# Inverse row sums turned and spread by DMA, three banks for turned halves, values in batches of four key tiles

## The edit

The chunk's row sums get an inverse of 32 columns (eight used); VectorE turns it in blocks of 32 x 32, SyncE stores it to DRAM in four pieces and loads it back spread over 32 partitions per head. GpSimd's spread, TensorE's turning of it and ScalarE's taking of it are gone. The freed half of the output bank and the second output bank are used otherwise: the turned halves rotate over three banks, the output has one. The values run as four key tiles at every fourth tile. ScalarE makes the high copies of tiles 2, 3, 6 and 7 of eight. VectorE takes the negated maximum before the high copy, and divides at tile 2 instead of 4. GpSimd's bias work waits for tile counts of its own.

```diff
 INVERT_AT = 3
-DIVIDE_AT = 4
+DIVIDE_AT = 2
 TRAIL = 3
-SCALAR_COPIES = (0, 2, 4)
+SCALAR_COPIES = (2, 3, 6, 7)
 FIRST_BIAS = 2
 AHEAD = 3
+T_BANKS = 3
+V_BATCH = 4
 LATE = 2
...
         self.o = nc.dram_tensor("attended_t", [SLOTS, P, CHUNK], F32).ap()
+        self.inverses = nc.dram_tensor("inverse_sums", [GROUPS * CHUNKS, HG * QT, P], F32).ap()
         self.flags = nc.dram_tensor("maybe_zero_rows", [P, TILES], F32).ap()
...
         probs = m.sb("probs", [P, 2, HG, NT, CHUNK])
-        row_sums = m.sb("row_sums", [P, 2, QT, HG])
-        inverse = m.sb("inverse", [P, 2, QT, HG])
+        row_sums = m.sb("row_sums", [P, 2, HG, QT])
+        inverse = m.sb("inverse", [P, 2, HD])
+        inverse_t = m.sb("inverse_t", [P, 2, HD])
         divisor = m.sb("divisor", [P, 2, CHUNK])
-        inverse_wide = m.sb("inverse_wide", [P, 2, QT, HG, HD])
         out_t = m.sb("out_t", [P, 2, CHUNK])
         s_ps = m.ps("s_ps", [P, 2, N])
-        t_ps = m.ps("t_ps", [P, 2, HALF])
-        o_ps = m.ps("o_ps", [P, 2, HALF])
+        t_ps = m.ps("t_ps", [P, T_BANKS, HALF])
+        o_ps = m.ps("o_ps", [P, HALF])
...
         inverted = m.sem("inverted")
-        spread = m.sem("spread")
-        taken = m.sem("taken")
+        inverse_turned = m.sem("inverse_turned")
+        inverse_stored = m.sem("inverse_stored")
+        divisor_loaded = m.sem("divisor_loaded")
+        cleared = m.sem("cleared")
         out_ready = m.sem("out_ready")
...
         LAST_CHUNK = GROUPS * CHUNKS
+        BLOCKS = P // HD
...
             return engine_copy(probs[:, t // CT % 2, t // QT % HG, keys, t % QT * P:(t % QT + 1) * P],
-                               t_ps[:, half].rearrange("p (k n) -> p k n", k=NT // 2))
+                               t_ps[:, (2 * n + half) % T_BANKS].rearrange("p (k n) -> p k n", k=NT // 2))
...
                 sp.dma_start(scratch.o[d + LATE], out_t[:, d % 2]).then_inc(out_stored[d % 2], 16)
...
+            def store_inverse(d):
...
+                sp.wait_ge(inverse_turned, d + 1)
+                for a in range(BLOCKS):
+                    sp.dma_start(scratch.inverses[d, :, a * HD:(a + 1) * HD], inverse_t[a * HD:a * HD + HG * QT, d % 2]).then_inc(inverse_stored, 16)
...
+            def load_divisor(d):
+                sp.wait_ge(inverse_stored, 16 * BLOCKS * (d + 1))
+                for j in range(HG):
+                    sp.dma_start(divisor[j * HD:(j + 1) * HD, d % 2].rearrange("p (u n) -> p u n", u=QT),
+                                 scratch.inverses[d, j * QT:(j + 1) * QT].partition_broadcast(HD)).then_inc(divisor_loaded, 16)
...
                 for j in range(HG):
-                    if j == HG // 2 and cc >= 2:
-                        store(cc - 2)
                     if c == CHUNKS - 1 and r + 1 < GROUPS:
...
                         load_qk(r + 1, j)
+                    if j == 0 and cc >= 2:
+                        store(cc - 2)
+                    if j == 1 and cc:
+                        store_inverse(cc - 1)
+                    if j == 2 and cc:
+                        load_divisor(cc - 1)
                 if c == 0 and r % KD == 1 and b < B - 1:
...
                     load_v(r + 1)
-            for d in range(LAST_CHUNK - 2, LAST_CHUNK):
-                store(d)
+            store(LAST_CHUNK - 2)
+            store_inverse(LAST_CHUNK - 1)
+            load_divisor(LAST_CHUNK - 1)
+            store(LAST_CHUNK - 1)
             for i in range(2):
...
         def _(pool):
-            def spread_inverse(d):
-                pool.wait_ge(inverted, d + 1)
-                if d >= 2:
-                    pool.wait_ge(pv_done, d - 1)
-                nc.gpsimd.tensor_copy(inverse_wide[:, d % 2], inverse[:, d % 2].unsqueeze(3).broadcast_to([P, QT, HG, HD])).then_inc(spread, 1)
...
             def make_bias(b, q):
...
                 pool.sem_clear(sem)
+            nc.gpsimd.memset(inverse[:], 0.0).then_inc(cleared, 1)
             if layer == 0:
...
                 pool.wait_ge(first_ready, FIRST_BIAS)
-            for cc in range(LAST_CHUNK + 1):
-                r, c = cc // CHUNKS, cc % CHUNKS
-                b, turn = cc // (KD * CHUNKS), cc % (KD * CHUNKS)
-                if layer == 0 and b < B:
-                    if cc < CHUNKS - 1:
-                        for u in range(QT):
-                            make_bias(0, (cc + 1) * QT + u)
-                    elif b + 1 < B and turn >= CHUNKS and turn < CHUNKS + NT:
-                        make_bias(b + 1, turn - CHUNKS)
-                if cc:
-                    spread_inverse(cc - 1)
+                for q in range(FIRST_BIAS, NT):
+                    make_bias(0, q)
+                for b in range(1, B):
...
+                    for q in range(NT):
+                        pool.wait_ge(negated, ((b - 1) * KD + 1) * TILES + q * CT)
+                        make_bias(b, q)
...
                 nc.scalar.activation(rows[:, n % 4], rows[:, n % 4], ACT.Exp, bias=neg_max[:, n // TILES % 2, t:t + 1], scale=-1.0,
-                                     accum_out=row_sums[:, n // CT % 2, n % QT, n // QT % HG:n // QT % HG + 1]).then_inc(exp_done, 1)
...
-            def take(d):
-                act.wait_ge(pv_done, d + 1)
-                if d >= 2:
-                    act.wait_ge(out_ready, d - 1)
-                nc.scalar.activation(divisor[:, d % 2], o_ps[:, d % 2, CHUNK:], ACT.Copy).then_inc(taken, 1)
+                                     accum_out=row_sums[:, n // CT % 2, n // QT % HG, n % QT:n % QT + 1]).then_inc(exp_done, 1)
...
                     copy(nc.scalar.copy, n, 1).then_inc(high_copied_s, 1)
-                if n % CT == 0 and cc >= 2:
-                    take(cc - 2)
-            for d in range(LAST_CHUNK - 2, LAST_CHUNK):
-                take(d)
...
                 dve.wait_ge(exp_done, (d + 1) * CT)
-                nc.vector.reciprocal(inverse[:, d % 2], row_sums[:, d % 2]).then_inc(inverted, 1)
+                nc.vector.reciprocal(inverse[:, d % 2, 0:HG * QT], row_sums[:, d % 2].rearrange("p j u -> p (j u)")).then_inc(inverted, 1)
+                dve.wait_ge(inverted, d + 1)
+                nc.vector.transpose(inverse_t[:, d % 2], inverse[:, d % 2]).then_inc(inverse_turned, 1)
...
             def divide(d):
-                dve.wait_ge(taken, d + 1)
+                dve.wait_ge(pv_done, d + 1)
+                dve.wait_ge(divisor_loaded, 16 * HG * (d + 1))
                 if d >= 2:
                     dve.wait_ge(out_stored[d % 2], 16 * (d // 2))
-                nc.vector.tensor_tensor(out_t[:, d % 2], o_ps[:, d % 2, 0:CHUNK], divisor[:, d % 2], ALU.mult).then_inc(out_ready, 1)
+                nc.vector.tensor_tensor(out_t[:, d % 2], o_ps[:, 0:CHUNK], divisor[:, d % 2], ALU.mult).then_inc(out_ready, 1)
...
+            dve.wait_ge(cleared, 1)
             if layer == 1:
...
             for x in range(LAST + TRAIL):
+                if x < LAST:
+                    negate(x)
                 if x >= TRAIL:
                     copy_high(x - TRAIL)
-                if x < LAST:
-                    negate(x)
                 cc = x // CT
...
                 flag(GROUPS - 1)
+            divide(LAST_CHUNK - 2)
             invert(LAST_CHUNK - 1)
-            for d in range(LAST_CHUNK - 2, LAST_CHUNK):
-                divide(d)
+            divide(LAST_CHUNK - 1)
...
                 for half, turned in ((0, low_turned), (1, high_turned)):
-                    if n and half == 0:
...
+                    if n >= 2 and half == 0:
+                        wait_high(pe, n - 1)
+                    if n and half == 1:
                         pe.wait_ge(low_copied, n)
-                    if n and half == 1:
-                        wait_high(pe, n)
                     for k in range(NT // 2):
-                        last = nc.tensor.transpose(t_ps[:, half, k * P:(k + 1) * P], rows[:, n % 4, half * HALF + k * P:half * HALF + (k + 1) * P], ident[:])
+                        last = nc.tensor.transpose(t_ps[:, (2 * n + half) % T_BANKS, k * P:(k + 1) * P], rows[:, n % 4, half * HALF + k * P:half * HALF + (k + 1) * P], ident[:])
                     last.then_inc(turned, 1)
...
                     wait_high(pe, (d + 1) * CT)
-                    if d >= 2:
-                        pe.wait_ge(out_ready, d - 1)
+                    if d:
+                        pe.wait_ge(out_ready, d)
                     if d % CHUNKS == 0:
...
                 for j in range(HG):
-                    nc.tensor.matmul(o_ps[j * HD:(j + 1) * HD, d % 2, 0:CHUNK], v[:, r % 2, kt, j * HD:(j + 1) * HD],
-                                     probs[:, d % 2, j, kt], start=(kt == 0), stop=(kt == NT - 1), skip_group_check=True)
...
-            def turn_inverse(d):
-                pe.wait_ge(spread, d + 1)
-                for u in range(QT):
-                    last = nc.tensor.transpose(o_ps[:, d % 2, CHUNK + u * P:CHUNK + (u + 1) * P],
```

(16 more changed lines are left out.)

## What the kernel has to compute

```python
def _layernorm(x, axis=-1, eps=1e-05):
    m = jnp.mean(x, axis=axis, keepdims=True)
    v = jnp.var(x, axis=axis, keepdims=True)
    return (x - m) / jnp.sqrt(v + eps)
...
    # layer 0: B, N, D, H = (8, 1024, 384, 12), HD = 32
        scores = jnp.einsum('bhqd,bhkd->bhqk', q, k) / jnp.sqrt(jnp.asarray(HD, input_graph.dtype))
        adj_e = adj[:, None, :, :]
        scores = scores + beta * adj_e
        scores = jnp.where(adj_e > 0, scores, jnp.asarray(-9000000000000000.0, scores.dtype))
        probs = jax.nn.softmax(scores, axis=-1)
        out = jnp.einsum('bhqk,bhkd->bhqd', probs, v)
...
    # layer 1
        a = jnp.einsum('bnhd,bmhd->bhnm', q, k) * SCALE + encoding_bias[:, None, :, :]
        pad_mask = jnp.all(a == 0, axis=-1)
        a = jnp.where(pad_mask[..., None], -jnp.inf, a)
        a = jax.nn.softmax(a, axis=-1)
        a = jnp.nan_to_num(a)
        o = jnp.einsum('bhnm,bmhd->bnhd', a, v).reshape(B, N, HIDDEN)
        return o @ Wo.T + bo
    h = jnp.maximum(_layernorm(x, axis=-1), 0.0)
    x = x + _L0_gnn_ref(h, adj, ...)
    h = jnp.maximum(_layernorm(x, axis=-1), 0.0)
    x = x + _L1_gnn_ref(h, adj, ...)
    return x
```

## The kernel as it stood

| quantity | value |
|---|---|
| device time, median of 3 (range) | 4130.3 us (4128.89 to 4135.14) |
| profiled execution, its time / its span | 4131.11 us / 4129.6 us |
| mean granted TensorE clock | 0.976 of full speed |
| busy share of the span: PE, PEld, DVE, ACT, POOL | 95%, 70%, 74%, 76%, 19% |
| 3000 to 3100 us (attention, layer 1): PE, DVE, ACT busy | 100.00, 80.69, 93.77 us |
| chunks (spreads by GpSimd) in 2500 to 3900 us | 87 |
| turns (L695), whole span | 12288, 1647.5 us busy |
| scores (L683), whole span | 3072, 1113.6 us busy |
| values (L708), whole span | 12288 records, 821.1 us busy |

### Profiler output for the unedited kernel

How to read it: one execution, slowest core, us unless ns; L and a number is a source line. 1 busy time by engine, 2 the same in 40 slices (tenths; PEclk the granted TensorE clock), 3 DMA queues, 4 the chain that set the end, 5 groups by cost and what they waited for, 6 DMA issues and landing times. The chain is left out here.

```text
span 4129.6 us, 86188 instructions
## 1 busy us (share of the span) xinstructions
PE 3924.2 (95%) x32136; PEld 2884.9 (70%) x32136; DVE 3038.9 (74%) x5554; ACT 3136.0 (76%) x5776; POOL 790.3 (19%) x481
## 2 busy tenths in 40 slices
PE   7996999999999999999699979999999999999968
PEld 6885666666666666666488866667666676676658
DVE  5664677877777878787566668788888888878755
ACT  3233898989898989899422259999999999999951
POOL 0002743443434352520000000000000000000016
PEclk9998999999999999999799999999999999999989
DMA  5556333333424242432377754334343333342328
GB/s 201 226 233 199 94 95 105 91 117 85 128 68 136 61 136 68 128 80 77 130 276 284 277 168 130 94 107 109 97 131 95 104 97 110 91 134 63 97 97 285
DMA packets 212735, 547.54 MB, mean 133 GB/s; under 512 B 34385, under 2 KB 91633, under 8 KB 212369
## 3 DMA queue, kind: packets, MB, share of 16 engines
q1 hardware_dynamic: 199202, 487.50, 38.3%
q0 software_dynamic: 13168, 55.05, 4.0%
HBM read 366.24 MB, written 176.18 MB: 131 GB/s over the span
## 5 line engine op out<-in xcount | busy, mean ns | idle before, releaser
L620 DVE CUSTOM_DVE_ANT_0 rows_attend<-s_ps_attend,bias_attend 128x1024 f32<-128x1024 f32 x1536 | 1838.9, 1216 | 67.9 <-PE s_ps_attend L683 47.1
L575 ACT ACTIVATE rows_attend<-rows_attend,neg_max_attend 128x1024 f32<-128x1024 f32 x1536 | 1798.5, 1171 | 49.2 <-DVE neg_max_attend L620 30.6
L695 PE MATMUL t_ps_attend<-ident_attend,rows_attend 128*128 128x128 f32 x12288 | 1647.5, 276 | 3.2 <-ACT probs_attend L470 3.0
L695 PEld LDWEIGHTS t_ps_attend<-ident_attend,rows_attend 128*128 128x128 f32 x12288 | 1383.7, 141 | 363.3 <-issue 229.2
L470 ACT COPY probs_attend<-t_ps_attend 128x512 f32<-128x512 f32 x2112 | 1190.2, 594 | 231.0 <-PE t_ps_attend L695 191.9
L683 PE MATMUL s_ps_attend<-k_st_attend,q_st_attend 128*128 128x512 f32 x3072 | 1113.6, 444 | 54.9 <-DMA k_st_attend<-k_parts 41.2
L470 DVE COPY probs_attend<-t_ps_attend 128x512 f32<-128x512 f32 x960 | 662.8, 690 | 626.7 <-PE t_ps_attend L695 626.7
L708 PE MATMUL o_ps_attend<-probs_attend,v_attend 128*32 128x256 f32 x12288 | 821.1, 385 | 0.0
L683 PEld LDWEIGHTS s_ps_attend<-k_st_attend,q_st_attend 128*128 128x128 f32 x3072 | 467.9, 192 | 295.3 <-issue 233.8
L537 POOL COPY inverse_wide_attend<-inverse_attend 128x256 f32<-128x256 f32 x192 | 77.2, 402 | 2360.7 <-DVE inverse_attend L625 2360.6
L708 PEld LDWEIGHTS o_ps_attend<-probs_attend,v_attend 128*32 128x32 f32 x12288 | 321.0, 109 | 261.3 <-issue 128.0
(11 more groups left out here) (48 smaller groups left out, 1607.8 us busy)
## 6 DMA issues: line engine op xcount, KB each, us to landing
q_st_attend<-q_parts SPq DMA_DIRECT2D x768, 128.0 KB, 3.0
k_st_attend<-k_parts SPq DMA_DIRECT2D x768, 128.0 KB, 3.4
bias_attend<-in_adj SPq DMA_DIRECT2D x128, 512.0 KB, 7.6
q_parts<-parts_project SPq DMA_DIRECT2D x48, 1024.0 KB, 3.9
k_parts<-parts_project SPq DMA_DIRECT2D x48, 1024.0 KB, 3.9
x_project<-in_x POOLq DMA_DIRECT2D x18, 1536.0 KB, 7.5
v_rows<-v_out_project SPq DMA_DIRECT2D x32, 768.0 KB, 4.3
v_attend<-v_rows SPq DMA_DIRECT2D x48, 512.0 KB, 3.5
```

The costliest lines, as they stand in the source:

```text
L575: nc.scalar.activation(rows[:, n % 4], rows[:, n % 4], ACT.Exp, bias=neg_max[:, n // TILES % 2, t:t + 1], scale=-1.0, accum_out=row_sums[: ...
L620: nc.vector.tensor_tensor_reduce(out=rows[:, n % 4], in0=s_ps[:, n % 2], in1=bias[:, b % 2, q], scale=-1.0, scalar=BIG, op0=ALU.add, op1=A ...
L695: last = nc.tensor.transpose(t_ps[:, half, k * P:(k + 1) * P], rows[:, n % 4, half * HALF + k * P:half * HALF + (k + 1) * P], ident[:])
```

## Timing with the edit

Run time went down by 4.8%.

The changed kernel takes 3932.7 us (median of 4 runs, 3926.4 to 3933.5) against 4131.6 us of the kernel before measured beside it (4128.9 to 4135.1). The ratio is 0.9515, 95% interval 0.9498 to 0.9531: 199 us less, inside the forecast range.

What follows compares the result with a forecast made beforehand. ScalarE was taken to bound an attention chunk at 15.3 us (TensorE 14.6), 0.8 us less, saving 150 us over 192 chunks; with 35 us from layer 0's spread, 4130 - 150 - 35 = 3945 us, range 3875 to 4030.

Steps and rivals of the forecast that it cites:

- The inverse off TensorE: In attention, turning the wide inverse leaves TensorE: 0.44 us busy, of which an estimated 0.25 us a chunk is exposed.
- The spread behind the bias work in layer 0: TensorE waits six times for GpSimd's spread, 29.8 us in 1200 us; the DMA path saves an estimated 35 us.
- The wait at the low turns: In attention, the next tile's low turns wait for the low copy, 1.2 us per chunk; three banks mostly remove it.
- The batches: Values of four key tiles in a row delay ScalarE's next turned tile some 2 us; 0.5 us a chunk added.
- ScalarE sets a chunk at 15.3 us: In attention, ScalarE limits: exponentials and copies 14.8 us a chunk plus 0.5 us for the values, 0.8 us less than before.
- The inverse comes back in time: Inverse stores and loads by DMA have over ten microseconds before the division needs them.
- the strongest way to lose: Inverse returns behind the big loads, four-tile batches starve ScalarE 1 us twice per chunk: about 4190 us; slower given 0.06.

## Looking back

### Why the prediction was right or wrong

The kernel got 199 us faster, 3932.7 us against the 3945 forecast. The sum was nearly right, in part by luck: one of its terms was four times too large, and a gain that it left out stood in for it.

- **Main cause.** No single part carries the gain. Added one after the other to the kernel before, the new path of the inverse took it from 4131.6 to 4046.4 us (85 us), the third bank with its one output bank to 3994.4 (52), ScalarE's copies at tiles 2, 3, 6 and 7 with VectorE's new order to 3974.7 (20), and the values by four to 3932.7 (42). The path of the inverse is the largest, and about half of it is time in layer 0 that TensorE lost while the spread queued behind GpSimd's bias work.
- **The inverse off TensorE: right.** The forecast said 0.25 us a chunk. With the path alone, 95 chunks of layer 1 took 21.3 us less, 0.22 each.
- **The spread behind the bias work in layer 0: right, and a little more than forecast.** The forecast was 35 us; with the path alone layer 0 lost 41.6 us more than layer 1. TensorE's idle time in it fell from 36.5 to 7.0 us. The forecast did not name the granted clock, which fell behind such a wait (0.57 of full speed from 689 to 693 us) and no longer does.
- **The wait at the low turns, "1.2 us per chunk", freed by the third bank: wrong, four times too large.** The idle rows of the weight loads before the turns were read as lost time, which gave TensorE 14.6 us a chunk. With path and bank, those rows went from 71.3 us in 63 chunks to none, and the chunk shrank by 0.27 us. All the while the products' row showed TensorE busy, for 999.8 of 1000 us with the path alone and for 998.8 with the bank: the weight loads of the turns paused while the scores' products still ran. The Trainium skill, "TensorE: Matmul & The Clock Gate", section "Step-by-step: what each phase is for", says that TensorE can pull weight loads ahead of running products; the trace agrees, as the weight loads of 3007.20 in the changed kernel run beside the scores' products of 3006.89 to 3007.60. The part of the row that was real shows in the starts. In the kernel before, two tiles took 3.99 us, from the turns of 3107.56 to these:

```profile
3111.55 0.56 PEld L695 LDWEIGHTS t_ps_attend<-ident_attend,rows_attend 128*128 128x128 f32 x5 [0.33 <-issue]
```

- With path, bank and the new copies, but values still by two, they take 3.87, or 15.5 a chunk, with the products going on without a wait. So with values by two no bank could have brought a chunk to 14.6.
- **The batches: left out of TensorE's sum.** The forecast counted them only as a cost to ScalarE. The kernel with values by two runs at 15.5 us a chunk; with values by four it took 42 us less, since every switch to the values and back costs TensorE something. 32 value products take 1.86 us where twice 16 take 2.0, and the turns ahead of values are 0.15 us longer than ahead of scores, twice less a chunk. This gain filled the hole that the oversized wait had left in the sum.
- **ScalarE sets a chunk at 15.3 us: the number right (15.24), the reason only in part.** The terms came out close. In the changed kernel exponentials start 1.61 us apart with one copy between them (3007.27 to 3008.88) and 2.09 with two (3008.88 to 3010.97), 14.8 us for eight. The step across each batch of values takes 1.79 and 1.84 us instead of 1.61, 0.4 a chunk where the forecast had put 0.5. What failed is the step that makes ScalarE's work the limit. ScalarE was busy for 99.1% of layer 1, but with one of its copies given to VectorE (95.9% busy) both layers kept their lengths, 1458.4 and 1447.5 us, and the wait at the batch grew by what the copy had taken. The Trainium skill, "Perfetto Trace Analysis", section "Identifying the Most-Contended Engine", takes the engine with the highest occupancy as the one to optimize first; by this run the measurement decides otherwise here. What the trace suggests instead is a ring. The turns after a batch of values release a low copy, then two exponentials with a copy between them must pass ScalarE in order before the last tile of the four can be turned, and only then come the next values. ScalarE's high copies lie beside this ring; one of the four was tested. In the first four tiles VectorE's high copy of tile 1, behind division and reciprocal, ends last, by 0.08 us. With the reciprocal moved from tile 3 to tile 5 an undisturbed chunk went from 15.21 to 15.10 us. That agrees with the ring, but the whole kernel took 10 us more, since loads of the next group came later (their waits rose from 55.8 to 96.8 us). For the second four tiles the ring is read from the timeline and wasn't tested by a run of its own.
- **The inverse comes back in time: right, and the strongest way to lose is real.** In the changed kernel the spread inverse is asked for at 3010.69, and the division that needs it stands a chunk after that of 3005.67, near 3020.9. Only two divisions in the whole kernel wait for it. With the reciprocal at tile 5 and the stores put behind the third head's loads 33 divisions waited 86.8 us more, the products waited 118.7 us for keys instead of 38.8, and the kernel took 4052.1 us.

What bank and batches are worth depends on the rest. With everything else of the change, two banks took 4224.1 us, slower than the kernel before: VectorE takes the negated maximum before the high copy there, and with two banks the high turns wait for that copy three times a chunk (55.8 us in 1000), which is some 60% of what a chunk lost.

### What to carry to other kernels

An idle row of TensorE's weight loads is not lost time as it stands, and a full row of products is no proof that nothing is lost, as it was full in the kernel before too: compare the starts of the same product group from round to round. An engine that is busy 99% of the time need not set the pace if some of its work lies beside the ring that does; take a piece of its work away before building on it. A small helper that leaves a queue it shares with long work can be worth more than the time it takes itself, but a round trip by DMA that replaces it joins another queue, and its place there has to be found anew.

### What the runs showed of the hardware

I had not expected how full SyncE's queue is at a group's change. In the kernel after (start and duration of the issues of one group's change, x4 is four issues):

```profile
2529.31 2.67 SPq L486 DMA_DIRECT2D q_st_attend<-q_parts  x4
...
2538.11 1.61 SPq L504 DMA_DIRECT2D inverse_sums<-inverse_t_attend  x4
...
2544.17 1.81 SPq L509 DMA_DIRECT2D divisor_attend<-inverse_sums  x4
...
2547.88 1.81 SPq L488 DMA_DIRECT2D k_st_attend<-k_parts  x4
```

Four issues take 1.6 to 2.7 us of SyncE in this stretch, whether they carry 512 KB or, by the view of the DMA issues, 4 x 1 KB; away from it four such stores take 1.29 us (at 2521.18). From 2529.31 to 2549.69 it issues 41 transfers, 20.4 us, which is more than the chunk of 15.2 us, so each further wait in that queue lands on the next group's loads. The Trainium skill, "DMA: Bandwidth & Descriptors", section "Anatomy of one DMA — SWDGE (gpsimd) path", puts the fixed cost of a transfer issued by GpSimd mostly into its completion and only some 50 ns into the sequencer's dispatch; no run here tests that figure. On SyncE's queue an issue of such a four took 0.4 to 0.7 us of the issuing engine in this stretch, and that is what ran out.

TensorE's idle time cost more than itself. In layer 0 of the kernel before, after some 4 us without products, the granted clock from 689 to 693 us was 0.57, near 1.2 GHz, and 1.00 before and after.
